# Gated cross-attention and expert layers on eight cores: expert weights in 768 KB loads, routing of batch 0 in the tail, 16-head projections in two sums

## The chip, the cores and the metric

The kernel runs on the eight cores of one Trainium2 chip. Every core does the same program on two of the sixteen batches, with no exchange between cores. The metric is device microseconds (us) of the slowest core, median of the runs. TensorE (PE) multiplies, VectorE (DVE) and ScalarE (ACT) work element by element and can read PSUM, GpSimd (POOL) works in SBUF alone, SyncE (SP) only issues transfers.

## The reference, cut to what matters

```python
x = x + tanh(g_xattn[0]) * L0_xattn(ctx, layernorm(x))   # 8 heads, keys: 1444 context rows + the 100 latents
x = x + tanh(g_ffn[0])   * L0_ffn(layernorm(x))          # three 128x128 matrices, tanh
x = x + tanh(g_xattn[1]) * L1_xattn(layernorm(x), ctx)   # 16 heads, keys: 1444 context rows
x = x + tanh(g_ffn[1])   * L1_ffn(layernorm(x))          # 8 experts, top 2 by rank of the logits, softmax of the two
# attention: softmax(q k^T / 8) v, heads of width 64; expert: rmsnorm(silu(h Wg^T) * (h Wu^T) Wd^T) * gate
# x is 16 x 100 x 128, ctx 16 x 1444 x 128; each of Wg, Wu, Wd is 8 x 512 x 128 (transposed for Wd)
```

## The kernel before

**Jobs and steps.** A core's attention is four jobs: layer 0 for batch 0 and 1, then layer 1 for batch 0 and 1. Query and key matrices are folded ahead into one 128x128 matrix per head (`Amat`), value and output matrices into another (`Mmat`), by twelve "folds" of float32 matmuls. The rows of a job (heads x 100 queries) are cut into tiles of 128: 7 + 7 + 13 + 13 = 40 tiles, one per step. A step `g` does on TensorE the scores of tile `g` against all keys (L698 to L700, float16 high and low halves, three products), the pieces planned ahead of the values, the values of tile `g-3` or `g-4` (L720 to L724), and the pieces planned behind. VectorE finds the row maximum (L1154, in layer 1 L1156), does its events, the low half of the probabilities of the tile before (`prob_lo`, L1131) and the reciprocal of the row sum (L1139 to L1144). ScalarE does the exponential (L922), moves the values out (`ZT`, L878 or L880) and makes the high half (L900, and the few columns of L904). SP turns both halves by a transposing transfer (L464); `Phi` and `Plo` have two buffers, so L904 and L1131 of a tile wait for the transposes of the tile two before.

**The order is written by hand.** `PROLOGUE`, `FIRST[step]`, `LAST[step]` and `TAIL` are lists of pieces; each engine walks the same lists and works in order, with semaphores between them. All pieces share one PSUM bank (`side`), so a piece on TensorE waits for `piece_done` of the piece before it. The pieces: `T` transposes of x, `Q` the folded queries of four heads, `X` transposes of the context of batch 1, `fold`, `O` the sum over heads of `ZT` and `Mmat` added to x (8 heads in layer 0, 16 in layer 1), `F`, `H`, `R`, `Y` small products; `stats`, `apply`, `rank`, `exps`, `route`, `out_rms` are events of the other engines.

**The prologue** (L780 to L803 on TensorE) warms the engine with transposes of the identity (`keep_clock`), turns the latents of batch 0 (`T`), the first context chunk, then computes folds 0 and 1 (which ScalarE copies), turns the second chunk, computes the first `Q`, turns the third chunk and the latents of batch 1. Chunks are normalised by ScalarE (first) and VectorE (`chunk_norm`, second and third). SP loads the raw folds in three parts, the last, of 2 MB, ahead of the first transposes.

**Expert weights** are 24 pieces of 256 KB (8 experts x gate, up, down). ScalarE's queue issues one load per step (`weights`, L883 to L889) into one of four staging buffers in `wraw`, GpSimd scales each and splits it into halves (`w_split`, L562 to L564). The steps are those from 12 on without 16, 18, 19 and 31; a piece is loaded two steps before its split.

**The tail** (`TAIL`, L146) interleaves 16 expert units (8 per batch; `gu` gate and up, `down`), the last four value steps and the projection, norms, router and ranks of batch 1. For batch 0 the same happens inside the steps: `O` of job 2 in step 31, `H`, `R`, then `rank` in steps 35 to 37 (L1087 to L1105, VectorE), `exps` in step 37 (GpSimd), `route` in step 39.

Of the kernel before, what the change touches and what calls it, by code (L numbers as in the profile page):

```python
# [24 lines left out]
P = 128  # L25
# [55 lines left out]

LATENTS, PRE_FFN, PRE_L1, PRE_MOE, MOE_IN, MOE_OUT = range(6)
# [3 lines left out]
PROLOGUE = [("T", 0, LATENTS), ("Q", 0, 0), ("T", 1, LATENTS)]  # L86
# [28 lines left out]
for _b, _q in ((0, (14, 16, 22)), (1, (25, 28, 30))):  # L115
    _s = JOBS[_b].first + JOBS[_b].T + (3 if _b == 0 else 4)
    first(_s, ("O", _b), ("stats", _b, PRE_FFN), ("apply", _b, PRE_FFN))
# [28 lines left out]
TAIL = [("gu", 0), ("down", 0), ("step", NT), ("step", NT + 1), ("gu", 1), ("down", 1), ("step", NT + 2), ("gu", 2), ("down", 2), ("step", NT + 3),  # L146
        ("gu", 3), ("O", 3), ("stats", 1, PRE_MOE), ("down", 3), ("apply", 1, PRE_MOE), ("gu", 4), ("T", 1, PRE_MOE),
# [3 lines left out]
        ("down", 11), ("gu", 12), ("down", 12), ("gu", 13), ("down", 13), ("gu", 14), ("out_rms", 0), ("down", 14), ("gu", 15),  # L151
        ("down", 15), ("gu", 16), ("T", 0, MOE_OUT), ("down", 16), ("Y", 0)]
# [37 lines left out]
SP_WORK[0] += [("turn_back", 0, 0), ("turn_back", 0, 1)]  # L190
# [9 lines left out]
for _n, _g in enumerate([g for g in range(12, NT) if g not in (16, 18, 19, 31)][:WPIECES]):  # L200
    ACT_WORK[_g - 2].append(("weights", _n))
# [38 lines left out]
def flamingo_core(nc, a):  # L240
    ctx = ExitStack()
    with ctx:
# [3 lines left out]
        def sem(name):  # L246
# [59 lines left out]
        wstage = wraw[:, 16:32, :].rearrange("p (n f) c -> p n (f c)", n=4)  # L306
# [67 lines left out]
        def _(sp):  # L374
# [14 lines left out]
            sp.dma_start(wraw[:, 16:48, :], a["folds"][:, 16:48, :]).then_inc(S["fold_in"], 16)  # L389
            sp.dma_start(rest_params[:, :], a["rest_params"]).then_inc(S["rest_params_in"], 16)  # L390

# [17 lines left out]
            def copy_tail(b):  # L409

                if b == 0:
                    sp.wait_ge(S["normed"], 2)
# [20 lines left out]
            def copy_tail(b):  # L433

                if b == 0:
                    sp.wait_ge(S["normed"], 2)
# [29 lines left out]
            turns = {f.__name__: f for f in (turn_back, load_turned, copy_tail, stack)}  # L466
# [10 lines left out]
        def _(pool):  # L477
# [77 lines left out]
            def w_split(n):  # L555
                e, k, s = n // 3, n % 3, n % 4
# [4 lines left out]
                pool.wait_ge(S[f"wstage_{s}"], 16 * (n // 4 + 1))  # L561
                plink(g_.tensor_scalar(wstage[:, s, :], wstage[:, s, :], WSCALE, 1.0, ALU.mult, ALU.mult))  # L562
                plink(g_.tensor_copy(wThi[:, e, k, :], wstage[:, s, :]))  # L563
                g_.tensor_tensor(wTlo[:, e, k, :], wstage[:, s, :], wThi[:, e, k, :],  # L564
                                 ALU.subtract).then_inc(S["w_split"], 1)
# [53 lines left out]
        def _(pe):  # L619
# [20 lines left out]
            def piece(e):  # L640
# [3 lines left out]
                if kind == "T" and e[2] == MOE_OUT:  # L644
                    if e[1]:
                        keep_clock(8)
                    pe.wait_ge(S["acc_ready"], E * (e[1] + 1))
                    last = tr(side[:, 0:NQ], acc[:NQ, e[1], :], ident[:NQ, :NQ])
                elif kind == "T":
                    pe.wait_ge(S["xq_ready"], APPLY[e[1:]] + 1 if e[2] else 1)  # L650
                    last = tr(side[:, 0:NQ], xq[:NQ, e[1], :], ident[:NQ, :NQ])
                elif kind == "Q":
                    job = JOBS[e[1]]
                    for s in range(GROUP):
                        last = mm(side[:, s * NQ:(s + 1) * NQ], Amat[:, job.head0 + e[2] * GROUP + s, :],
                                  latT(job.batch), start=True, stop=True)
                elif kind == "X":
                    pe.wait_ge(S["normed_b1"], e[2] + 1)
                    last = turn_context(side, e[1], e[2])
                elif kind == "O":  # L660
                    job = JOBS[e[1]]
                    pe.wait_ge(S["zt_done"], job.first + job.T)
                    for h in range(job.heads):
                        last = mm(side[:NQ, 0:C], ZT[:, h * NQ:(h + 1) * NQ], Mmat[:, job.head0 + h, :],  # L664
                                  start=(h == 0), stop=(h == job.heads - 1))
# [115 lines left out]
            keep_clock(32)  # L781
            pe.wait_ge(S["zeros_ready"], 1)

            def first_context(k):
                if k:
                    pe.wait_ge(S["normed"], k)
                else:
                    pe.wait_ge(S["normed_first"], 1)
                turn_context(banks[:, 4 + k, :], 0, k).then_inc(S["xt_turned"], 1)
# [3 lines left out]
            pe.wait_ge(S["first_fold_in"], 16)  # L793
            for n in range(FIRST_FOLDS):
                fold(n, banks[:, n, :]).then_inc(S["fold_ready"], 1)
            first_context(1)
            keep_clock(5, 3)
            pe.wait_ge(S["fold_done"], FIRST_FOLDS)
            piece(PROLOGUE[1])
            first_context(2)  # L800
            piece(PROLOGUE[2])
# [13 lines left out]
        def _(act):  # L815
# [53 lines left out]
            def turned_values(n):  # L869
# [5 lines left out]
                elif t == 0:  # L875
                    act.wait_ge(S["piece_ready"], PIECE["O", job.index - 1] + 1)
# [86 lines left out]
            for n in range(FIRST_FOLDS):  # L963
                act.wait_ge(S["fold_ready"], n + 1)
                copy_fold(n, banks[:, n, :]).then_inc(S["fold_done"], 1)
            first_context(1)
            piece(PROLOGUE[1])
            first_context(2)
            piece(PROLOGUE[2])
# [16 lines left out]
        def _(dve):  # L986
# [359 lines left out]
```

## Time and profile before

| | |
|---|---|
| median of 3 runs | 274.7 us (274.58 to 277.2) |
| the profiled execution's own time | 274.25 us |
| its span, core 7 (the slowest; eight cores 263.2 to 272.5 us) | 272.5 us |
| busy on core 7: TensorE | 242.0 us (89%) |
| VectorE | 225.4 us (83%) |
| ScalarE | 190.4 us (70%) |
| GpSimd | 143.2 us (53%) |

The span goes from the first to the last instruction of a core; 1.75 us of the execution's time lie around it. Engines overlap, so busy shares don't add up, and TensorE's matmuls are pipelined, so that its share is not the share of its peak. A row of the timeline gives start, duration, engine, line, operation, output and inputs, and in brackets how long the engine was idle before it and what ended that. The granted clock is TensorE's, as a share of 2.4 GHz.

### The profile page before, as it was taken

How to read it: one execution, taken by the hardware profiler on the slowest of the kernel's cores; microseconds unless marked ns; L12 is line 12 of the kernel's file. 1: busy time of each engine (PE TensorE's matmuls, PEld its weight loads, DVE VectorE, ACT ScalarE, POOL GpSimd, SP SyncE). 2: the span in 40 equal slices, each digit the busy share in tenths (PEclk: the TensorE clock that was granted, in tenths of full speed). 3: DMA queues.
4: the chain of work that ended last, by engine and by line, in shares of the span. 5: the costliest groups of instructions: out<-in, count | busy, mean ns of one | idle time of the engine just before them, and what ended most of it. 6: DMA issues, size and time to landing. Idle time of an engine off the chain costs nothing.

```text
span 272.5 us, 7064 instructions; the slowest of 8 cores (263.2 to 272.5 us)
## 1 busy us (share of the span) xinstructions
PE 242.0 (89%) x2769; PEld 194.4 (71%) x2769; DVE 225.4 (83%) x423; ACT 190.4 (70%) x369; POOL 143.2 (53%) x159
## 2 busy tenths in 40 slices
PE   7798588989978899998989999889898878999984
PEld 7675366867766678686767877587676578999983
DVE  2948999998989989889888897958999974369994
ACT  1546787759967769877689695865787783436683
POOL 4705424950184997034999294306799490024543
PEclk9869999999999999999999999979999997999998
DMA  6599999988899999999999999898999984000000
GB/s 171 178 271 253 233 205 171 170 165 151 159 200 207 234 204 124 208 172 178 261 174 239 174 232 179 172 173 185 196 252 204 210 182 78 2 2 4 4 2 15
DMA packets 128762, 44.93 MB, mean 165 GB/s; under 512 B 123734, under 2 KB 124378, under 8 KB 128602
## 3 DMA queue, kind: packets, MB, share of 16 engines
q1 hardware_dynamic: 124986, 37.93, 76.3%
q10 hardware_dynamic: 3744, 6.56, 10.5%
q8 instruction: 22, 0.36, 0.6%
q14 instruction: 10, 0.08, 0.2%
HBM read 13.63 MB, written 0.10 MB: 50 GB/s over the span
## 4 chain that ended last, share of the span: by engine, by line
PE 37%; DVE 28%; ACT 11%; issue 9%; DMA 6%; POOL 4%; SPq 3%; POOLq 0%; DVEq 0%; ACTq 0%
DVE Plo L1131 13%; PE banks L664 5%; PE banks L698 4%; PE banks L624 4%; PE banks L720 4%; PE banks L700 4%; PE banks L699 4%; PE banks L722 3%; PE banks L721 3%; SPq L464 3%; ACT Phi L900 3%; DMA pt_first<-Plo 2%; DMA pt_first<-Phi 2%; ACT prob L922 2%; DVE mx L1154 2%
## 5 line engine op out<-in xcount | busy, mean ns | idle before, releaser
L900 ACT ACTIVATE Phi<-prob,rinv 128x1444 f16<-128x1444 f32 (+3 forms) x40 | 61.1, 1528 | 29.7 <-DVE rinv L1144 29.7
L1131 DVE SCALAR_TENSOR_TENSOR Plo<-prob,rinv,Phi 128x1444 f16<-128x1444 f32 (+3 forms) x40 | 80.1, 2003 | 0.8 <-DMA pt_first<-Plo 0.6
L922 ACT ACTIVATE prob<-banks,negm 128x772 f32<-128x772 f32 (+3 forms) x54 | 62.8, 1165 | 9.4 <-DVE negm L1156 5.3
L698 PE MATMUL banks<-XThi,QThi 128*128 128x512 f16 (+4 forms) x134 | 47.1, 352 | 6.4 <-ACT prob L922 5.5
L1156 DVE TENSOR_REDUCE negm<-banks 128x1 f32<-128x1444 f32 (+1 forms) x26 | 43.0, 1655 | 5.1 <-PE banks L700 4.8
L700 PE MATMUL banks<-XThi,QTlo 128*128 128x512 f16 (+4 forms) x134 | 46.8, 349 | 0.0
L699 PE MATMUL banks<-XTlo,QThi 128*128 128x512 f16 (+4 forms) x134 | 46.8, 349 | 0.0
L564 POOL TENSOR_TENSOR space<-wraw,space 128x512 f16<-128x512 f32 x24 | 36.1, 1503 | 2.0
L720 PE MATMUL banks<-pt_first,Xhi 128*128 128x128 f16 (+2 forms) x185 | 30.2, 217 | 3.7 <-ACT ZT L880 3.7
L506 POOL TENSOR_TENSOR xrstd<-xvar,minus_half 100x1 f32<-100x1 f32 (+1 forms) x10 | 11.0, 1101 | 41.7 <-DVE xvar L1019 35.5
L722 PE MATMUL banks<-pt_first,Xlo 128*128 128x128 f16 (+2 forms) x185 | 30.3, 217 | 0.0
L721 PE MATMUL banks<-pt_first,Xhi 128*128 128x128 f16 (+2 forms) x185 | 30.2, 217 | 0.0
L698 PEld LDWEIGHTS banks<-XThi,QThi 128*128 128x128 f16 (+2 forms) x134 | 13.1, 98 | 18.8 <-ACT prob L922 5.7
L1154 DVE TENSOR_REDUCE mx<-banks 128x1 f32<-128x772 f32 (+1 forms) x28 | 25.6, 948 | 0.5 <-PE banks L700 0.3
L562 POOL TENSOR_SCALAR wraw<-wraw 128x512 f32<-128x512 f32 x24 | 20.3, 845 | 9.4 <-DMA wraw<-in_experts 9.4
L563 POOL CAST space<-wraw 128x512 f16<-128x512 f32 x24 | 21.7, 905 | 1.6
L720 PEld LDWEIGHTS banks<-pt_first,Xhi 128*128 128x128 f16 x185 | 18.0, 100 | 5.4 <-ACT ZT L880 4.7
L594 POOL TENSOR_TENSOR coef<-coef,minus_half 100x1 f32<-100x1 f32 x16 | 8.8, 553 | 24.7 <-ACT coef L952 24.7
L700 PEld LDWEIGHTS banks<-XThi,QTlo 128*128 128x128 f16 (+2 forms) x134 | 13.1, 98 | 11.9
L699 PEld LDWEIGHTS banks<-XTlo,QThi 128*128 128x128 f16 (+2 forms) x134 | 13.2, 98 | 9.6
L755 PE MATMUL banks<-hThi,space 128*128 128x100 f16 x128 | 18.3, 209 | 0.0
L756 PE MATMUL banks<-hTlo,space 128*128 128x100 f16 x128 | 18.3, 208 | 0.0
(195 smaller groups left out, 723.9 us busy)
## 6 DMA issues: line engine op xcount, KB each, us to landing
wraw<-in_experts ACTq DMA_DIRECT2D x24, 256.0 KB, 3.8
wraw<-in_folds SPq DMA_DIRECT2D x1, 2048.0 KB, 14.1
space<-in_ctx_T SPq DMA_DIRECT2D x2, 722.0 KB, 5.6
wraw<-in_folds SPq DMA_DIRECT2D x2, 512.0 KB, 6.9
rest_params<-in_rest_params SPq DMA_DIRECT2D x1, 708.0 KB, 16.2
space<-in_ctx_main SPq DMA_DIRECT2D x1, 704.0 KB
pt_first<-Phi SPq DMA_TRANSPOSE x22, 4.3
pt_first<-Plo SPq DMA_TRANSPOSE x22, 4.5
```

What stands on the lines that cost most here:

```text
L564: g_.tensor_tensor(wTlo[:, e, k, :], wstage[:, s, :], wThi[:, e, k, :], ALU.subtract).then_inc(S["w_split"], 1)
L698: mm(out, qh, XThi[:, b, s], start=True, stop=False)
L699: mm(out, qh, XTlo[:, b, s], start=False, stop=False)
L700: last = mm(out, ql, XThi[:, b, s], start=False, stop=True)
L720: mm(out, xh, ph, start=(kt == 0), stop=False)
L721: mm(out, xh, pl, start=False, stop=False)
L722: mm(out, xl, ph, start=False, stop=False)
L900: fn(Phi[:r, h, 0:keys], prob[:r, h, 0:keys], ACT.Copy, scale=rinv[:r, h:h + 1]).then_inc(S["hi_ready"], 1)
L922: fn(prob[:r, h, key:key + width], flat[:r, base:base + width], ACT.Exp, bias=negm[:r, h:h + 1], accum_out=lsum[:r, h, part:part + 1]).the ...
L1131: v.scalar_tensor_tensor(out=Plo[:r, h, cols], in0=prob[:r, h, cols], scalar=rinv[:r, h:h + 1], in1=Phi[:r, h, cols], op0=ALU.mult, op1=AL ...
L1154: v.reduce_max(mx[:r, h, part:part + 1], scores, AX.X).then_inc(S["max_ready"], 1)
L1156: v.reduce_max(negm[:r, h:h + 1], scores, AX.X, negate=True).then_inc(S["negm_ready"], 1)
```

## The change

- The 24 loads become 8, one per expert (`k p f -> p k f`), issued two steps before the expert's first split. Staging: experts 0, 2, 4, 6 in `wraw[16:28]`, 1, 3, 5 in the end of `space`, 7 in `wraw[28:40]`. A load waits until the expert two before it is wholly split. The splits stay 24 and keep their steps. The first SiLU (ScalarE) now waits for all 24, since `wraw[28:40]` overlaps the tail's buffers.
- `rank`, `exps`, `route` of batch 0 move out of steps 35 to 39 into the tail, between its first units.
- `O` of jobs 2 and 3 is two sums of 8 heads: the first half in step 29 (job 2) and step 38 (job 3), the second where the whole was.
- Prologue: folds 0 and 1 come before all else on TensorE; both latents' `T` come before `Q`; fold 0 is copied by VectorE, fold 1 by ScalarE; the second chunk is normalised by GpSimd in two operations; the 2 MB fold load is issued on SP behind the transposes of the first context.
- In the tail `out_rms`, `T`, `Y` of batch 0 come two units earlier.

```diff
+O_PARTS = (1, 1, 2, 2)
-PROLOGUE = [("T", 0, LATENTS), ("Q", 0, 0), ("T", 1, LATENTS)]
+PROLOGUE = [("T", 0, LATENTS), ("T", 1, LATENTS), ("Q", 0, 0)]
+first(29, ("O", 2, 0))
+last(38, ("O", 3, 0))
-first(_s, ("O", 2), ("stats", 0, PRE_MOE), ("apply", 0, PRE_MOE))
+first(_s, ("O", 2, 1), ("stats", 0, PRE_MOE), ("apply", 0, PRE_MOE))
-for _part in range(3):
-    last(_s + 4 + _part, ("rank", 0, _part))
-last(_s + 6, ("exps", 0, 0), ("exps", 0, 1))
-last(_s + 8, ("route", 0))
-TAIL = [("gu", 0), ("down", 0), ("step", NT), ("step", NT + 1), ("gu", 1), ("down", 1), ("step", NT + 2), ("gu", 2), ("down", 2), ("step", NT + 3),
-        ("gu", 3), ("O", 3), ("stats", 1, PRE_MOE), ("down", 3), ...
+TAIL = [("gu", 0), ("down", 0), ("rank", 0, 0), ("step", NT), ("rank", 0, 1), ("step", NT + 1), ("rank", 0, 2), ("gu", 1), ("down", 1),
+        ("exps", 0, 0), ("step", NT + 2), ("exps", 0, 1), ("gu", 2), ("down", 2), ("route", 0), ("step", NT + 3),
+        ("gu", 3), ("O", 3, 1), ("stats", 1, PRE_MOE), ("down", 3), ...
-        ("down", 11), ("gu", 12), ("down", 12), ("gu", 13), ("down", 13), ("gu", 14), ("out_rms", 0), ("down", 14), ("gu", 15),
-        ("down", 15), ("gu", 16), ("T", 0, MOE_OUT), ("down", 16), ("Y", 0)]
+        ("down", 11), ("gu", 12), ("down", 12), ("out_rms", 0), ("gu", 13), ("down", 13), ("T", 0, MOE_OUT), ("gu", 14), ("down", 14), ("Y", 0),
+        ("gu", 15), ("down", 15), ("gu", 16), ("down", 16)]
-SP_WORK[0] += [("turn_back", 0, 0), ("turn_back", 0, 1)]
+SP_WORK[0] += [("turn_back", 0, 0), ("turn_back", 0, 1), ("load_folds",)]
+SPLIT_STEPS = [g for g in range(12, NT) if g not in (16, 18, 19, 31)][:WPIECES]
+for _e in range(E):
+    ACT_WORK[SPLIT_STEPS[3 * _e] - 2].append(("weights", _e))
...
             g_.tensor_tensor(lat_shift[:, :], lnl_b_col, lnm_b_col, ALU.subtract).then_inc(S["lat_shift_ready"], 1)
+            pool.wait_ge(S["ctx_rstd"], 2)
+            plink(g_.tensor_tensor(rows, raw[0][:, lo:hi, :], mv[:, lo:hi, 0:1].to_broadcast(shape), ALU.subtract))
             ctx_power(2, *CHUNKS[2])
+            g_.tensor_tensor(rows, rows, rstd_k[:, lo:hi].unsqueeze(2).to_broadcast(shape), ALU.mult).then_inc(S["normed_mid"], 1)
...
-            keep_clock(32)
+            keep_clock(34)
+            pe.wait_ge(S["first_fold_in"], 16)
+            for n in range(FIRST_FOLDS):
+                fold(n, banks[:, n, :]).then_inc(S["fold_ready"], 1)
+            piece(PROLOGUE[0])
+            first_context(0)
+            piece(PROLOGUE[1])
+            keep_clock(4, 3)
+            pe.wait_ge(S["fold_done"], FIRST_FOLDS)
+            piece(PROLOGUE[2])
             first_context(1)
             first_context(2)
...
+            def weights(e):
+                s = stage_of(e)
+                if e == 0:
+                    act.wait_ge(S["piece_ready"], PIECE["fold", 7] + 1)
+                elif e == 1:
+                    act.wait_ge(S["x_lo"], 2)
+                elif e == E - 1:
+                    act.wait_ge(S["piece_ready"], PIECE["fold", 11] + 1)
+                else:
+                    act.wait_ge(S["w_split"], 3 * (e - 1))
+                act.dma_start(stages[s], a["experts"][e].rearrange("k p f -> p k f")).then_inc(S[f"stage_{s}"], 16)
...
             def gate_up(u):
                 act_halves(u - 1)
+                if u == 0:
+                    act.wait_ge(S["w_split"], WPIECES)
```

## Rows read from the trace of the kernel before

**Rows 1.** Cores: span and mean granted clock, three of eight

```profile
core 2: 263.2 us, clock 0.997
...
core 6: 271.1 us, clock 0.992
core 7: 272.5 us, clock 0.972
```

**Rows 2.** Windows of core 7: busy (instructions) by engine, PEclk, DMA share, GB/s

```profile
10.00:15.00 5.00, 4.85 (x27) 4.32 (x28) 4.22 (x18) 3.06 (x7) 2.48 (x7) 0.64 0.95 275
```

**Rows 3.** Timeline of core 7, the prologue

```profile
1.91 6.67 PE L635 MATMUL banks<-ident 128*128 128x128 f32 x32 [1.91 <-POOL ident L492]
...
9.28 0.60 DVE L1272 TENSOR_SCALAR xq<-x,xmv,xsm 100x128 f32<-100x128 f32 x2
...
18.73 0.31 PE L651 MATMUL banks<-ident,xq 100*128 100x100 f32 x1 [0.35 <-DVE QTlo L1063]
...
19.41 0.43 ACT L845 ACTIVATE XThi<-banks,lat_shift,norm_params 128x100 f16<-128x100 f32 x1
...
20.06 1.95 DVE L1154 TENSOR_REDUCE mx<-banks 128x1 f32<-128x772 f32 x2 [0.34 <-PE banks L700]
```

**Rows 4.** Timeline of core 2, the prologue

```profile
8.39 0.60 DVE L1272 TENSOR_SCALAR xq<-x,xmv,xsm 100x128 f32<-100x128 f32 x2
...
10.12 1.71 PE L624 MATMUL banks<-wraw 64*128 64x128 f32 x16
...
16.36 1.94 DVE L1154 TENSOR_REDUCE mx<-banks 128x1 f32<-128x772 f32 x2 [0.76 <-PE banks L700]
```

**Rows 5.** Timeline of core 6, VectorE: first maximum; projection of job 2

```profile
15.59 1.94 DVE L1154 TENSOR_REDUCE mx<-banks 128x1 f32<-128x772 f32 x2 [0.76 <-PE banks L700]
...
182.41 0.29 DVE L1066 TENSOR_TENSOR x<-banks,x 100x128 f32<-100x128 f32 x1 [1.39 <-PE banks L664]
```

**Rows 6.** Timeline of core 7, projection of job 2 in step 31

```profile
178.37 5.38 PE L664 MATMUL banks<-Mmat,ZT 128*100 128x128 f32 x32 [1.95 <-ACT ZT L880]
...
183.78 0.29 DVE L1066 TENSOR_TENSOR x<-banks,x 100x128 f32<-100x128 f32 x1 [3.06 <-PE banks L664]
```

**Rows 7.** Timeline of core 7, VectorE: steps 35 to 39 and the first unit

```profile
204.15 0.87 DVE L1091 TENSOR_TENSOR route<-route,rest_params 100x8 f32<-100x8 f32 x1
...
205.81 1.66 DVE L1156 TENSOR_REDUCE negm<-banks 128x1 f32<-128x1444 f32 x1
...
210.62 1.66 DVE L1156 TENSOR_REDUCE negm<-banks 128x1 f32<-128x1444 f32 x1
...
214.90 1.66 DVE L1156 TENSOR_REDUCE negm<-banks 128x1 f32<-128x1444 f32 x1
...
218.44 1.63 DVE L1156 TENSOR_REDUCE negm<-banks 64x1 f32<-64x1444 f32 x1
...
230.50 0.58 DVE L1194 TENSOR_TENSOR QTlo<-wraw,QThi 128x400 f16<-128x400 f32 x1 [2.33 <-ACT QThi L937]
```

**Rows 8.** The page's part 6, transfers: count, size of each, median us to landing

```profile
wraw<-in_experts ACTq DMA_DIRECT2D x24, 256.0 KB, 3.8
```

**Rows 9.** Timelines of ScalarE in step 13, core 7 then core 6

```profile
98.54 0.31 ACT L904 ACTIVATE Plo<-prob,rinv 32x16 f16<-32x16 f32 x1 [0.19 <-DMA pt_first<-Plo]
...
98.81 0.31 ACT L904 ACTIVATE Plo<-prob,rinv 32x16 f16<-32x16 f32 x1 [1.85 <-DMA pt_first<-Plo]
```

**Rows 10.** Waits of core 7: us in total, times, longest us

```profile
ACT Plo L904 <- DMA pt_first<-Plo: 3.4, 4, 1.4
```

**Rows 11.** Timelines of core 7, GpSimd (`exps`, last split), then ScalarE (first SiLU)

```profile
215.07 2.00 POOL L580 TENSOR_TENSOR route<-euler,route 100x4 f32<-100x4 f32 x2 [3.58 <-DVE route L1105]
...
223.33 1.15 POOL L564 TENSOR_TENSOR space<-wraw,space 128x512 f16<-128x512 f32 x1
...
225.44 0.50 ACT L943 ACTIVATE wraw<-banks 128x400 f32<-128x400 f32 x1
```

**Rows 12.** Chain that ended last, core 7: start, us, what

```profile
236.61 3.54 PE banks L664 x32
```

More of the change, by code:

```diff
@@ L116 @@
     _s = JOBS[_b].first + JOBS[_b].T + (3 if _b == 0 else 4)
-    first(_s, ("O", _b), ("stats", _b, PRE_FFN), ("apply", _b, PRE_FFN))
+    first(_s, ("O", _b, 0), ("stats", _b, PRE_FFN), ("apply", _b, PRE_FFN))
     last(_s, ("T", _b, PRE_FFN))
@@ L199 @@
 ACT_WORK = [[] for _ in range(NT)]
-for _n, _g in enumerate([g for g in range(12, NT) if g not in (16, 18, 19, 31)][:WPIECES]):
-    ACT_WORK[_g - 2].append(("weights", _n))
+SPLIT_STEPS = [g for g in range(12, NT) if g not in (16, 18, 19, 31)][:WPIECES]
+for _e in range(E):
+    ACT_WORK[SPLIT_STEPS[3 * _e] - 2].append(("weights", _e))
 NORM_COLS = 4 + 5
@@ L305, in flamingo_core @@
         PThi, PTlo = ([pt_first[:, n, w, :] for n in range(2)] + [pt_third[:, w, :], pt_fourth[:, w, :]] for w in range(2))
-        wstage = wraw[:, 16:32, :].rearrange("p (n f) c -> p n (f c)", n=4)
+        stages = [w.rearrange("p (n f) -> p n f", n=3) for w in (
+            wraw[:, 16:28, :].rearrange("p n c -> p (n c)"), space[:, E * 3 * FF - 3 * FF:E * 3 * FF],
+            wraw[:, 28:40, :].rearrange("p n c -> p (n c)"))]
         wsm = sb("wsm", [P, 5, C])
@@ L366, in fold_members, with stage_of @@
             return dst, scale, [(half(wraw[:, left + h // 2, :], h), half(wraw[:, right + h // 2, :], h)) for h in heads]
+        def stage_of(e):
+            return 2 if e == E - 1 else e % 2
         def latT(b):
@@ L388, in _, with load_folds @@
             sp.dma_start(wrT[:, :], a["router"]).then_inc(S["small_in"], 16)
-            sp.dma_start(wraw[:, 16:48, :], a["folds"][:, 16:48, :]).then_inc(S["fold_in"], 16)
             sp.dma_start(rest_params[:, :], a["rest_params"]).then_inc(S["rest_params_in"], 16)
+            def load_folds():
+                sp.dma_start(wraw[:, 16:48, :], a["folds"][:, 16:48, :]).then_inc(S["fold_in"], 16)
             def turn_back(b, part):
@@ L411, in copy_tail @@
                 if b == 0:
-                    sp.wait_ge(S["normed"], 2)
+                    sp.wait_ge(S["normed"], 1)
                 else:
@@ L435, in copy_tail @@
                 if b == 0:
-                    sp.wait_ge(S["normed"], 2)
+                    sp.wait_ge(S["normed"], 1)
                 else:
@@ L464, in turn_prob @@
                     sp.dma_start_transpose(out, rows[:r, h, 0:blocks * P]).then_inc(S[f"{name}{slot}"], 16)
-            turns = {f.__name__: f for f in (turn_back, load_turned, copy_tail, stack)}
+            turns = {f.__name__: f for f in (turn_back, load_turned, copy_tail, stack, load_folds)}
             for n in range(NT):
@@ L555, in w_split @@
             def w_split(n):
-                e, k, s = n // 3, n % 3, n % 4
+                e, k = divmod(n, 3)
+                s = stage_of(e)
+                stage = stages[s][:, k, :]
                 if n == 0:
@@ L560, in w_split @@
                     pool.wait_ge(S["v_ready"], JOBS[3].first)
[L561 to L564, printed above, removed]
+                pool.wait_ge(S[f"stage_{s}"], 16 * (e // 2 + 1 if s < 2 else 1))
+                plink(g_.tensor_scalar(stage, stage, WSCALE, 1.0, ALU.mult, ALU.mult))
+                plink(g_.tensor_copy(wThi[:, e, k, :], stage))
+                g_.tensor_tensor(wTlo[:, e, k, :], stage, wThi[:, e, k, :],
                                  ALU.subtract).then_inc(S["w_split"], 1)
@@ L601, in _ @@
             g_.tensor_tensor(lat_shift[:, :], lnl_b_col, lnm_b_col, ALU.subtract).then_inc(S["lat_shift_ready"], 1)
+            lo, hi = CHUNKS[1]
+            rows, shape = norm[0][:, lo:hi, :], [P, hi - lo, C]
+            pool.wait_ge(S["ctx_rstd"], 2)
+            plink(g_.tensor_tensor(rows, raw[0][:, lo:hi, :], mv[:, lo:hi, 0:1].to_broadcast(shape), ALU.subtract))
             ctx_power(2, *CHUNKS[2])
+            g_.tensor_tensor(rows, rows, rstd_k[:, lo:hi].unsqueeze(2).to_broadcast(shape), ALU.mult).then_inc(S["normed_mid"], 1)
             latents_lo(0)
@@ L661, in piece @@
                     job = JOBS[e[1]]
-                    pe.wait_ge(S["zt_done"], job.first + job.T)
-                    for h in range(job.heads):
+                    share = job.heads // O_PARTS[e[1]]
+                    heads = range(e[2] * share, (e[2] + 1) * share)
+                    pe.wait_ge(S["zt_done"], job.first + -(-heads.stop * NQ // P))
+                    for h in heads:
                         last = mm(side[:NQ, 0:C], ZT[:, h * NQ:(h + 1) * NQ], Mmat[:, job.head0 + h, :],
-                                  start=(h == 0), stop=(h == job.heads - 1))
+                                  start=(h == heads[0]), stop=(h == heads[-1]))
                 elif kind == "fold":
@@ L780, in _ @@
             pe.wait_ge(S["ident_ready"], 1)
-            keep_clock(32)
+            keep_clock(34)
+            pe.wait_ge(S["first_fold_in"], 16)
+            for n in range(FIRST_FOLDS):
+                fold(n, banks[:, n, :]).then_inc(S["fold_ready"], 1)
             pe.wait_ge(S["zeros_ready"], 1)
             def first_context(k):
[L785 to L788, printed above, removed]
+                pe.wait_ge(S[("normed_first", "normed_mid", "normed")[k]], 1)
                 turn_context(banks[:, 4 + k, :], 0, k).then_inc(S["xt_turned"], 1)
@@ L875, in turned_values @@
                 elif t == 0:
-                    act.wait_ge(S["piece_ready"], PIECE["O", job.index - 1] + 1)
+                    act.wait_ge(S["piece_ready"], PIECE["O", job.index - 1, O_PARTS[job.index - 1] - 1] + 1)
                 if job.lat:
@@ L962, in _ @@
             first_context(0)
-            for n in range(FIRST_FOLDS):
-                act.wait_ge(S["fold_ready"], n + 1)
-                copy_fold(n, banks[:, n, :]).then_inc(S["fold_done"], 1)
+            act.wait_ge(S["fold_ready"], 2)
+            copy_fold(1, banks[:, 1, :]).then_inc(S["fold_done"], 1)
+            piece(PROLOGUE[1])
+            piece(PROLOGUE[2])
             first_context(1)
-            piece(PROLOGUE[1])
             first_context(2)
-            piece(PROLOGUE[2])
             fn(gt[:, :], gin, ACT.Tanh).then_inc(S["gates_tanh"], 1)
@@ L1274, in _ @@
             last.then_inc(S["xq_ready"], 1)
+            dst, scale, _ = fold_members(0)
+            dve.wait_ge(S["fold_ready"], 1)
+            v.tensor_scalar(dst, banks[:, 0, :].rearrange("p (s c) -> p s c", c=P), scale, None, ALU.mult).then_inc(S["fold_done"], 1)
             dve.wait_ge(S["ctx_2"], 32)
```

23 lines of the change are left out of this document (5 added, 18 removed).

## The prediction

> **What bounds the kernel now.** I read the cores first [rows 1]: core 7 ends last at 272.5 us, core 6 at 271.1, core 2, doing the same work, at 263.2. So a gain on core 7 counts only down to core 6. The granted clock says where one difference begins: core 7 has a mean of 0.972, and its window from 10 to 15 us shows 0.64 [rows 2], between the engine's two levels, 1.2 and 2.4 GHz. There TensorE had just stood idle: its warm-up ends at 1.91 + 6.67 = 8.58 [rows 3], and the latents that it turns next are ready only at 9.28 + 0.60 = 9.88. Core 7 starts its first maximum at 20.06, core 2 at 16.36, core 6 at 15.59 [rows 3 to 5].
>
> The timelines of VectorE come next, since it is behind nearly every wait of the steps. It does a step's maximum and low half back to back. In step 31 it stands 3.06 us for the projection of 16 heads, 32 float32 matmuls that take TensorE 5.38 us there at half clock, after 1.95 us of idle [rows 6]; the same sum takes 3.54 in the tail at full clock [rows 12]. Core 6 waits 1.39 us there [rows 5]. The ranks stand between two maxima [rows 7]: a step with no rank takes 218.44 - 214.90 = 3.54 us, those with rank 1 and rank 2 take 4.81 and 4.28. Last the waits for transfers: ScalarE's L904 waits for transposes, 3.4 us over core 7, 1.4 at most at once [rows 10], and up to 1.85 on core 6 where one large load, of 722 KB, runs beside the transposes [rows 9].
>
> The sum goes by the profiled execution, 274.25 us with a span of 272.5, so 1.75 around it. The median of the runs, 274.7, is 0.45 above. I add 2.2 to a span.
>
> **(a) Prologue.** The warm-up grows to 34 transposes, 34 x 6.67/32 = 7.1 us, so to 9.0 on core 7. The folds follow at once, 1.71 at full clock [rows 4], to 10.7: the engine no longer waits for the latents (9.88). From there the work is the old one without the folds. On core 2 the latents are ready at 8.99 and the first maximum comes at 16.36: 7.4, less 1.71, is 5.7. The second latents' `T` now stands ahead of `Q`; with ScalarE's copy that is 19.41 + 0.43 - 18.73 = 1.1 at most [rows 3]. So the first maximum comes at 10.7 + 5.7 + 1.1, about 17.4-17.5, on every core: 2.6 earlier on core 7, 1.8 later on core 6. GpSimd's two operations on the second chunk, which I have no row for, lie behind `Q` and its copies; the 2 MB load moves behind the first transposes and is first wanted in step 6. Both at 0 while that cover lasts; a late chunk would cost its lateness once.
>
> How much is carried on? By step 13 core 6 stands where core 7 does (98.81 against 98.54 [rows 9]), though it began 4.5 us earlier, so nothing; core 2's early start and early end speak for all. I take a third: core 7 -0.9 (0 to -2.6), core 6 +0.6 (0 to +1.8).
>
> **(b) First half of job 2's projection in step 29.** In step 31 sixteen matmuls are left, 1.8 us at full clock (half of 3.54). VectorE's wait of 3.06 on core 7 and 1.39 on core 6 goes; an add with its hand-over, 0.29 us and a little [rows 6], taken as 0.35, comes in step 29. The 1.8 us of TensorE in step 29 lie beside the maximum and low half, on which it waits anyway; uncovered they cost 1.8. Core 7 -2.7, core 6 -1.0.
>
> **(c) Ranks out of the steps.** Rank 0 holds the next maximum for 205.81 - 204.15 = 1.66; ranks 1 and 2 lengthen their steps by 4.81 - 3.54 = 1.27 and 4.28 - 3.54 = 0.74 [rows 7]. Together 3.67. In the tail the same chains stand on VectorE between the first product and `alo` of unit 0. In the old order the last `Plo` lay there too, and 2.33 us of idle behind it. 3.67 - 2.33 = 1.3 is not covered, and rank 0 now stands ahead of that last `Plo`. TensorE is busy with the values of the last tiles meanwhile; I take 0.9 of the 1.3 as lost. Net -2.8 (0, if the steps are paced by something else, to -3.67).
>
> GpSimd loses `exps` there, 3.58 us of waiting and 2.00 of work [rows 11]. This pays for the new wait of the first SiLU for all splits: the last split would end at 224.48 - 5.58 = 218.9, the SiLU, now at 225.44, moves to 219.5-220 by what (a) to (c) save. Behind that wait are unit 0 and, in ScalarE's order, the values of the last tiles. A tie by half a microsecond; 0, and up to +2 if a split is a little late.
>
> **(d) Job 3's projection in two.** The half that leaves the tail is -1.8 at full clock [rows 12]; the half in step 38 costs TensorE as much, partly beside VectorE's work: +1.1. Net -0.7 (-1.8 to +0.3 with a second add). `out_rms`, `T` and `Y` two units earlier, beside the units: 0.
>
> **(e) Loads of 768 KB.** Same bytes, 8 issues for 24. The present loads land in 3.8 us each [rows 8] and the waits of L904 are 3.4 us on core 7; if all of them are theirs and went, -3.4. The nearest row for a large load is the 722 KB one: beside it L904 waited 1.85 on core 6 and 0.19 on core 7 [rows 9]. Eight loads at 1.85 against the 3.4 lost today would be 14.8 - 3.4 = +11.4. I take +1.0: 0.55 a load, nearer to core 7's row, as a wait can only cost what L904's slack of a step leaves. By the Trainium skill, "DMA: Bandwidth & Descriptors", section "Queues, rings and completion order", each DMA engine takes turns between the queue rows that have work, a packet at a time; by that a load on ScalarE's queue slows the transposes on SP's for as long as it lasts. No row shows packets or turns; by the rule the time would be that of the first rival, 280.8, by core 7's row the 270.4 of the sum.
>
> **The sum.** Core 6: 271.1 + 0.6 - 1.0 - 2.8 - 0.7 + 1.0 = 268.2. Core 7: 272.5 - 0.9 - 2.7 - 2.8 - 0.7 + 1.0 = 266.4. Core 6 sets the end: 268.2 + 2.2 = 270.4.
>
> **Rivals.** *Large loads stall ScalarE* (other side): at each of eight loads L904 waits core 6's 1.85, so +11.4 in place of +1.0: 270.4 + 10.4 = 280.8, slower. For: [rows 9], core 6. Against: core 7, the same load, 0.19. It decides from where the loads cost 7.0 more than I take, (277.45 - 270.4 = 7.05) / 8 = 0.9 more a load, so about 1.4 each. Chance 0.11.
>
> *Loads cost something*: some 1.0 us a load, 8.4 - 3.4 = +5.0 for +1.0: 274.4, no change. Chance 0.15.
>
> *The steps don't use what VectorE is given*: (c) is worth 0, as TensorE or the transposes pace steps 35 to 38. 270.4 + 2.8 = 273.2, no change. For: TensorE is busy 89% of the span, more than VectorE's 83%. Against: the intervals of rows 7 lengthen by just what the ranks take. Chance 0.12.
>
> *The prologue doesn't do what it says*: the clock still falls, core 7 keeps 20.06 and loses its 0.9, 267.3, still under core 6. The time stays at 270.4, so it is inside the forecast.
>
> **How the numbers follow.** The forecast has 0.62. About 1% is what a measurement of this kernel can tell from no change: 2.75 us, so faster is under 271.95 and slower over 277.45. Faster 0.62; same 0.15 + 0.12 = 0.27; slower 0.11. The forecast's own range is 266.8 to 272.6: on core 6 the good ends of (a), (c) and (d) are worth 0.6 + 0.9 + 1.1 = 2.6 more and loads at nothing 1.0; the bad ends of (a) and (d) cost 1.2 + 1.0 = 2.2. The whole range takes in the two cases of no change and, above 274.4, most of the late split's 2: to 276.0. Below, it has 1.3 of today's transfer waits gone as well: 265.5. What is left out is the slow case, 0.11, and some in a hundred at either end.
>
> **What would show it.** (a) A granted clock near 1 on all cores from 10 to 15 us, and first maxima within a microsecond of 17.4. (b) VectorE's wait ahead of the add of step 31 under 0.5 us. (c) Intervals between the maxima of steps 35 to 38 near 3.6. (d) The tail's projection at 1.8. (e) L904's waits for transposes in total near 4.4 on each core, none over 1.5; the last split's end ahead of the first SiLU. The prediction is wrong where L904 waits at every load, where the first SiLU is released by GpSimd, or where maxima still lie 4.3 to 4.8 apart in steps 35 to 38.

## The result, and the profile after

The changed kernel is slower. Beside the kernel before on the same chip it takes 1.0226 times as long, interval 1.0162 to 1.0291; that ratio leaves out the two of its four runs in which cores of one die had a lower granted clock (289.9 and 290.5 us). Forecast were 270.4 us, range 265.5 to 276.0. The profiled execution took 279.68 us, its span is 278.0. The ratio makes 1.0226 x 274.7 = 280.9, the number of the first rival, 280.8; how far its mechanism held is said below.

Cores, span and mean granted clock, three of eight, to set beside [rows 1]:

```profile
core 2: 276.3 us, clock 0.975
...
core 6: 278.0 us, clock 0.969
core 7: 274.4 us, clock 0.975
```

Core 6 sets the end, as forecast, but 7 us later than before in place of 3 earlier. (5.6 of the 7 are lost by the low half of tile 12, before the first of the stalls shown here, see (a) below; so the means over the cores carry the argument, and core 6 shows the mechanism.) The page's list of transfers has five loads into `wraw` and three into `space`:

```profile
wraw<-in_experts ACTq DMA_DIRECT2D x5, 768.0 KB, 6.2
space<-in_experts ACTq DMA_DIRECT2D x3, 768.0 KB, 6.0
```

Three times the bytes land in 6 us for 3.8 [rows 8]. What it does beside them shows in the waits of core 6 (total us, times, longest us); L926 is ScalarE's L904 of before, L1154 is VectorE's low half:

```profile
ACT Plo L926 <- DMA pt_first<-Plo: 10.1, 4, 4.4
DVE Plo L1154 <- DMA pt_first<-Plo: 5.1, 2, 2.7
...
ACT Plo L926 <- DMA first_raw<-Plo: 2.7, 1, 2.7
DVE Plo L1154 <- DMA first_raw<-Plo: 1.5, 1, 1.5
```

Where they are, in the timeline of ScalarE on core 6, beside the loads of steps 13, 25, 32 and 35:

```profile
105.21 0.31 ACT L926 ACTIVATE Plo<-prob,rinv 32x16 f16<-32x16 f32 x1 [4.40 <-DMA pt_first<-Plo]
...
165.20 0.35 ACT L926 ACTIVATE Plo<-prob,rinv 128x72 f16<-128x72 f32 x1 [3.07 <-DMA pt_first<-Plo]
...
200.95 0.35 ACT L926 ACTIVATE Plo<-prob,rinv 128x72 f16<-128x72 f32 x1 [2.70 <-DMA first_raw<-Plo]
...
215.67 0.35 ACT L926 ACTIVATE Plo<-prob,rinv 128x72 f16<-128x72 f32 x1 [2.33 <-DMA pt_first<-Plo]
```

On this core four of eight loads hold ScalarE for 2.3 to 4.4 us; its row of before that is nearest had 1.85 [rows 9]. The last of the four has its load issued at 207.56. The summaries of SyncE's transposes on core 6, first those issued at 202.0 and 203.5, then those issued at 207.0 and 208.9, show what it waits for (the last line of each, landing: least, median, most):

```profile
L475 SPq DMA_TRANSPOSE wraw<-Phi x1: 1417/1417/1417, 202.0 to 202.0; - x1
L475 SPq DMA_TRANSPOSE wraw<-Plo x1: 1650/1650/1650, 203.5 to 203.5; - x1
...
DMA to landing us min/median/max: 3.6/3.8/4.0
...
L475 SPq DMA_TRANSPOSE pt_first<-Plo x1: 1793/1793/1793, 207.0 to 207.0; - x1
L475 SPq DMA_TRANSPOSE first_raw<-Phi x1: 4555/4555/4555, 208.9 to 208.9; - x1
...
DMA to landing us min/median/max: 7.9/8.3/8.6
```

The second pair takes twice as long beside the load, 8.3 us for 3.8, and one issue holds SyncE for 4.56 us in place of 1.42, so that the next transpose starts later too. Beside the four loads that stall, transposes of core 6 land after up to 12.3 (with the 722 KB load as well), 9.0, 9.1 and 8.6 us; beside the other four, of steps 10, 19, 22 and 28, after up to 8.6, 7.5, 7.4 and 5.9. Why the 8.6 of step 10 hold nobody is not shown.

So that all cores count, and not one alone, the table gives means over the eight cores: the start of the first low half (L1131 before), then the time from one low half to the next, summed over the steps named, then from the last low half to the core's end. Worked out from the starts in the timelines, us; differences in the text are taken before rounding:

```
                first  1-6   13-15  25-27  28-30  35-37   38    39   to end  mean end
before          25.4  34.1   16.5   14.8   15.3   14.4   3.6   6.4   45.2    268.2
changed         25.9  35.0   17.7   15.5   14.1   15.6   5.7   6.7   42.1    272.9
small loads     25.5  33.9   15.9   14.7   13.6   13.2   5.2   6.7   42.5    264.6
fold early      25.7  35.1   17.8   15.8   14.0   15.8   5.7   6.7   42.1    272.8
before + large  24.5  35.3   17.9   15.5   14.9   16.5   3.7   6.3   45.0    273.3
both back       25.5  33.5   15.9   14.5   13.8   13.7   5.3   6.7   42.3    265.2
three at once   25.4  35.5   18.2   15.5   14.8   16.5   5.6   6.7   42.3    274.5
three spread    25.5  36.0   16.5   14.9   13.9   13.1   5.3   6.7   42.7    267.8
two and one     25.5  36.4   19.1   14.1   14.4   13.3   5.7   6.7   43.3    272.2
large, moved    25.5  35.3   16.2   15.5   16.7   12.2   5.5   6.7   42.9    271.8
half ahead      25.4  35.1   16.0   15.4   13.8   14.4   4.9   6.7   43.1    268.6
tail whole      25.9  34.6   16.1   15.3   13.3   13.0   4.1   6.8   44.8    267.4
step 31 whole   25.5  34.7   15.8   15.0   15.2   13.4   5.2   6.7   42.7    267.3
ranks in steps  25.6  34.9   15.9   15.2   13.8   14.7   5.1   6.1   43.3    268.2
```

Where kernels are alike, a column scatters by up to 0.8 us, the way to the end by up to 1.2, and steps 1 to 6 by up to 3.

### The profile page after: what moved, and what is told of

It is laid out like the page before. It is cut to its first block, busy times and chain, and to the rows that moved or that the text cites. A ratio compares the mean times of both kernels' runs of the same rounds, so it can differ in the third digit from the quotient of the medians.

```text
span 278.0 us, 7053 instructions; the slowest of 8 cores (266.4 to 278.0 us)
## 1 busy us (share of the span) xinstructions
PE 241.6 (87%) x2770; PEld 193.2 (70%) x2770; DVE 222.7 (80%) x422; ACT 190.1 (68%) x368; POOL 146.8 (53%) x161
## 4 chain that ended last, share of the span: by engine, by line
PE 40%; DMA 19%; DVE 12%; SPq 9%; ACT 9%; issue 5%; POOL 4%; POOLq 0%; DVEq 0%; ACTq 0%
SPq L475 7%; DMA wraw<-Phi 6%; DMA pt_first<-Phi 5%; PE banks L740 5%; PE banks L741 5%; PE banks L742 5%; PE banks L718 5%; PE banks L719 4%; PE banks L720 4%; PE banks L642 3%; DVE Plo L1154 3%; PE banks L684 3%; DMA pt_first<-Plo 3%; DMA wraw<-Plo 3%; ACT prob L944 3%
## 5 line engine op out<-in xcount | busy, mean ns | idle before, releaser
L1154 DVE SCALAR_TENSOR_TENSOR Plo<-prob,rinv,Phi 128x1444 f16<-128x1444 f32 (+3 forms) x40 | 78.2, 1954 | 7.2 <-DMA pt_first<-Plo 5.1
L719 PE MATMUL banks<-XTlo,QThi 128*128 128x512 f16 (+4 forms) x134 | 47.4, 354 | 0.0
L740 PE MATMUL banks<-pt_first,Xhi 128*128 128x128 f16 (+2 forms) x185 | 31.6, 222 | 8.2 <-ACT ZT L897 4.8
L741 PE MATMUL banks<-pt_first,Xhi 128*128 128x128 f16 (+2 forms) x185 | 31.5, 222 | 0.0
L742 PE MATMUL banks<-pt_first,Xlo 128*128 128x128 f16 (+2 forms) x185 | 31.5, 222 | 0.0
L1177 DVE TENSOR_REDUCE mx<-banks 128x1 f32<-128x772 f32 (+1 forms) x28 | 25.9, 951 | 2.7 <-PE banks L720 2.4
L718 PEld LDWEIGHTS banks<-XThi,QThi 128*128 128x128 f16 (+2 forms) x134 | 13.2, 99 | 19.6 <-ACT prob L944 5.2
L740 PEld LDWEIGHTS banks<-pt_first,Xhi 128*128 128x128 f16 x185 | 18.5, 103 | 10.2 <-ACT ZT L897 5.4
L926 ACT ACTIVATE Plo<-prob,rinv 128x72 f16<-128x72 f32 (+3 forms) x40 | 13.0, 326 | 13.1 <-DMA pt_first<-Plo 10.1
L720 PEld LDWEIGHTS banks<-XThi,QTlo 128*128 128x128 f16 (+2 forms) x134 | 13.2, 99 | 12.2 <-issue 0.3
L577 POOL TENSOR_TENSOR space<-wraw,space 128x512 f16<-128x512 f32 x15 | 20.3, 1350 | 1.3
L719 PEld LDWEIGHTS banks<-XTlo,QThi 128*128 128x128 f16 (+2 forms) x134 | 13.3, 99 | 9.6 <-issue 0.3
L575 POOL TENSOR_SCALAR wraw<-wraw 128x512 f32<-128x512 f32 x15 | 16.4, 1095 | 6.7 <-DMA wraw<-in_experts 6.7
L741 PEld LDWEIGHTS banks<-pt_first,Xhi 128*128 128x128 f16 x185 | 18.4, 103 | 0.2
L742 PEld LDWEIGHTS banks<-pt_first,Xlo 128*128 128x128 f16 x185 | 18.5, 103 | 0.0
```

What stands on the lines that cost most here:

```text
L577: g_.tensor_tensor(wTlo[:, e, k, :], stage, wThi[:, e, k, :], ALU.subtract).then_inc(S["w_split"], 1)
L718: mm(out, qh, XThi[:, b, s], start=True, stop=False)
L719: mm(out, qh, XTlo[:, b, s], start=False, stop=False)
L720: last = mm(out, ql, XThi[:, b, s], start=False, stop=True)
L740: mm(out, xh, ph, start=(kt == 0), stop=False)
L741: mm(out, xh, pl, start=False, stop=False)
```

## The experiments

Ratios are to the kernel before, measured beside it. Two theories stood first: A, the large loads; B, the 2 MB fold load, which now stands ahead of the first transposes of the probabilities. B had this in the timeline of SyncE on core 6, and a wait of 3.37 us of TensorE for the first low half:

```profile
23.59 0.58 SPq L401 DMA_DIRECT2D wraw<-in_folds  x1
24.39 7.47 SPq L475 DMA_TRANSPOSE pt_first<-Phi  x1
```

**Small loads.**

```diff
-for _e in range(E):
-    ACT_WORK[SPLIT_STEPS[3 * _e] - 2].append(("weights", _e))
+for _n in range(WPIECES):
+    ACT_WORK[SPLIT_STEPS[_n] - 2].append(("weights", _n))
```

(staging, waits and the first SiLU's wait as before too)

> The changed kernel with the expert weights again in 24 loads of 256 KB, all else of the change kept. Theory A (a 768 KB load stretches the transposes beside it, and ScalarE and VectorE wait for them: 10.1 us of waits of ScalarE's Plo copy on core 6 of the changed kernel against 6.3 before, 10.3 against 2.2 on core 2): these waits fall to 2 to 6 us a core and the time to about 273.5. Theory B (the loss is the 2 MB fold load, which now stands ahead of the first transposes of the probabilities): the time stays within 1 us of the changed kernel's 279.7.

0.983, 0.969 to 0.996. From 1.023 that is 4%, more than the 2.2% that A gave it; the interval is wide, and two kernels below with 256 KB a step make it some 3.4% (0.988 and 0.989). The rest of the change is a gain. Over the eight cores ScalarE's waits for transposes fall from 10.3 to 4.1 us a core and VectorE's from 5.8 to 1.9. In the waits of core 6 (L914 is ScalarE's copy, L1140 the low half) ScalarE's for `pt_first` fall from 10.1 to 3.9 us, 1.3 at most:

```profile
ACT Plo L914 <- DMA pt_first<-Plo: 3.9, 5, 1.3
DVE Plo L1140 <- DMA pt_first<-Plo: 1.6, 3, 0.7
```

**Fold load early.**

```diff
-SP_WORK[0] += [("turn_back", 0, 0), ("turn_back", 0, 1), ("load_folds",)]
+SP_WORK[0] += [("turn_back", 0, 0), ("turn_back", 0, 1)]
+            sp.dma_start(wraw[:, 16:48, :], a["folds"][:, 16:48, :]).then_inc(S["fold_in"], 16)
             sp.dma_start(rest_params[:, :], a["rest_params"])...
```

> The changed kernel with the 2 MB fold load issued where it was, ahead of the transposes of the first context. Theory A: SyncE's first transpose of Phi, 7.5 us long on core 6 of the changed kernel, gets short, the first tiles' values come some 2 to 3 us earlier, but four stalls of 2 to 4 us beside the large loads stay: about 277. Theory B: the whole loss goes, 274 or less.

1.011, 1.004 to 1.019. B falls as the cause: the kernel is still slower, and its table row is that of the changed kernel. The ratio is 1.1% lower, but its interval overlaps that of the changed kernel, and the columns show no gain (mean end 272.8 against 272.9, steps 1 to 6 35.1 against 35.0): what TensorE waits less in steps 2 and 3 comes in steps 4 and 5. Whether the 1.1% is more than noise stays open; with small loads the same edit gains nothing (below).

**The large loads alone**, on the kernel before.

> The kernel before with the 768 KB loads alone. Theory A: ScalarE's waits for transposes rise to about 10 us a core, the time to about 280. Theory B: no change, within 1 us of 274.7.

1.017, 1.008 to 1.026, so the loads by themselves make a slower kernel. Steps 13 to 15, 25 to 27 and 35 to 37 rise by 1.4, 0.7 and 2.2 us.

**Both back**: small loads and early fold load.

> The changed kernel with the 24 small loads and the early fold load: prologue order, the two-part projections and the ranks in the tail are left. If A and B each explain their part: about 270.5, near the time that was predicted for the whole change. If the loss lies in the ranks, the projections or the prologue, it stays at 276 or more.

0.988, 0.983 to 0.993, 3.4 us under the 274.7 of before, where 4.3 were forecast for the whole change. From the small loads alone it doesn't differ beyond the intervals.

Next, what about a large load it is: its amount, its form, or the new staging. **Three at once**:

```diff
-    ACT_WORK[SPLIT_STEPS[3 * _e] - 2].append(("weights", _e))
+    for _k in range(3):
+        ACT_WORK[SPLIT_STEPS[3 * _e] - 2].append(("weights", _e, _k))
-    act.dma_start(stages[s], a["experts"][e].rearrange("k p f -> p k f"))...
+    act.dma_start(stages[s][:, k, :], a["experts"][e, k])...
```

> The changed kernel with each 768 KB load cut into three of 256 KB, all three issued one behind the other in the same step as the large one. Theory A1 (it is the amount that meets the transposes of one step that stalls ScalarE and VectorE): as the changed kernel, about 280, with steps 13, 25 and 35 at 8.0, 6.1 and 6.9 us (mean over the cores, between the low halves of two tiles). Theory A2 (it is the one large transfer, with its three blocks to a partition, that is slow): as the small loads, about 272, the three steps at 5.7 to 6.7, 4.6 and 4.8 to 5.3.

1.023, 1.008 to 1.038: as the changed kernel, in the columns too.

**Three spread**: the same with `SPLIT_STEPS[3 * _e + _k] - 2`.

> The same three loads of 256 KB for each expert, with the changed kernel's staging buffers and its wait of the first SiLU for all splits, but one load a step, two steps before its split. Theory A1: about 272, stalls of steps 13, 25 and 35 gone. Theory A3 (it is the new staging, its waits or the SiLU wait): about 280 as the changed kernel.

0.989, 0.984 to 0.994. Same pieces, staging and SiLU wait, one piece a step: the loss is gone. It is the amount that meets one step's transposes. Over the eight cores ScalarE's waits fall from 8.6 to 5.5 us a core and VectorE's from 4.3 to 2.1; one core of the spread kernel still has waits of 3.0. ScalarE's waits on core 0, where the fall is large, three at once:

```profile
ACT Plo L927 <- DMA pt_first<-Plo: 7.2, 4, 3.9
ACT Plo L927 <- DMA wraw<-Plo: 3.2, 1, 3.2
```

and spread:

```profile
ACT Plo L927 <- DMA pt_first<-Plo: 2.7, 5, 1.0
ACT Plo L927 <- DMA first_raw<-Plo: 1.2, 1, 1.2
```

**Two and one**: pieces 0 and 1 in the old step, piece 2 a step later.

```diff
+        ACT_WORK[SPLIT_STEPS[3 * _e] - 2 + _k // 2].append(("weights", _e, _k))
```

> The changed kernel's staging with 512 KB of each expert issued where the large load was and 256 KB one step later. Steps 13, 25 and 35 cost 1.9, 1.5 and 2.1 us over the small loads with 768 KB at once. Theory A1 with a threshold (the transposes' two buffers cover one load of 256 KB and a little): each costs 0.3 to 1.2, the time is 274 to 277. Rival (any load over 256 KB costs alike): 280 as the changed kernel.

1.000, 0.994 to 1.005, between the two. 512 KB cost nothing in steps 25 to 27 and 35 to 37 (14.1 and 13.3), where 768 KB cost 0.8 and 2.4 over small loads (the 0.8 is what is left of a step 25 of 6.1 us for 4.6, half of which the next two give back), but 3.2 in steps 13 to 15, where the 722 KB load of the turned context runs as well; 0.3 to 1.2 had been expected in each. This fits a threshold that counts all loads beside the transposes. It doesn't explain why two and one cost more in steps 13 to 15 than the whole load at once (19.1 against 17.7), so no threshold is pinned down here.

**Large loads moved.**

```diff
-    ACT_WORK[SPLIT_STEPS[3 * _e] - 2].append(("weights", _e))
+    ACT_WORK[{1: 14, 4: 26, 7: 29}.get(_e, SPLIT_STEPS[3 * _e] - 2)].append(("weights", _e))
```

> The changed kernel with three of the eight 768 KB loads in other steps, all else kept: expert 1's in step 14 for 13, expert 4's in 26 for 25, expert 7's in 29 for 35. Theory P (what a large load costs is set by what the step leaves: step 13 has the 722 KB load of the turned context in its transposes as well, 25 and 35 are short steps): steps 13 and 35 fall to 5.7 to 6.7 and 4.8 to 5.3 us, the steps that take the loads rise by less than 1 us each, the time is about 276. Rival Q (a large load costs its bytes wherever it stands): what steps 13, 25 and 35 lose, 14, 26 and 29 gain; the time stays at 280.

1.009, 1.004 to 1.014. Both theories are half right. Out of step 13, away from the other large load, the load costs nothing (16.2 against 15.9), though VectorE still waits 1.1 to 2.6 us for a transpose there: the steps beside it give it back. From 25 to 26 its cost only moves: 15.5 both times. From 35 to 29 the stall goes along: 35 to 37 fall by 3.5, 28 to 30 rise by 2.6, expert 5's load being a step ahead there.

The rest of the change, each on the kernel with small loads. **Job 2's projection whole in step 31** (`O_PARTS` 1 for job 2):

> The small loads (all else of the change) with job 2's projection whole in step 31 again. Theory (b) of the prediction: step 30 (the interval that holds the add) rises from 4.6 to about 6.2 us, step 28 or 29 falls by 0.3 or less, the time rises by 1.0 to 1.7 us. Rival: the wait goes over to the transposes or to TensorE in the next steps and the time stays.

0.999, 0.994 to 1.003; steps 28 to 30 take 15.2 for 13.6. The split of this sum is worth 1.6 us by the columns; the ratio says 1.1%, 3 us, against both back.

**Job 3's projection whole in the tail** (`O_PARTS` 1 for job 3):

> The small loads (all else of the change) with job 3's projection whole in the tail again. Theory: TensorE is the bound of step 38 and of the tail's start alike, so the half that leaves the tail comes back in step 38: step 38 falls from 5.15 to 3.7 us, the stretch from the last low half to the end rises by 1.8, the time changes by less than 1 us. The prediction had 0.7 us of gain from the split.

Its times are too few for a ratio. Step 38 falls by 1.1 to 4.1 us, and the way to the end rises by 2.2; on the cores that keep TensorE's clock there it rises from 42.1 to 44.2, by 2.1. So the split gains 1.0 to 1.2 by these columns, where 0.7 was forecast, no more than the way to the end scatters.

**Half ahead of the values** in step 38:

```diff
-last(38, ("O", 3, 0))
+first(38, ("O", 3, 0))
```

> The small loads (all else of the change), with the first half of job 3's projection ahead of the values of step 38 in place of behind them. Theory: VectorE's step 38, 5.15 us now against 3.61 before the change, is longer because the sum and its add stand between the values and the scores of step 39; ahead of the values the sum lies beside the maximum, so step 38 falls to about 3.7 and the time by 1.4, to about 271. Rival: TensorE is the bound of that step wherever the sixteen matmuls stand; step 38 keeps about 5.1.

0.994, 0.988 to 1.000: no gain, and step 38 keeps 4.9 of 5.2. The rival holds. TensorE has no hole in that step of core 6 of the changed kernel: scores to 221.6, values to 223.6, then the sum, then the scores that VectorE waits for.

```profile
223.57 1.94 PE L684 MATMUL banks<-Mmat,ZT 128*100 128x128 f32 x16
...
225.44 0.40 PE L718 MATMUL banks<-XThi,QThi 128*64 128x512 f16 x1
```

**Ranks in the steps again.**

> The small loads (all else of the change), with ranks, exps and route of batch 0 back in steps 35 to 39. The prediction's step: steps 35 to 37 are 2.8 to 3.7 us longer in sum. The rival, from the intervals of the runs so far (14.39 us in steps 35 to 37 before, 13.26 with small loads): only about 1.1 longer there, and step 39 is 0.4 shorter, so the time rises by some 0.7.

0.999, 0.995 to 1.004. The columns give 1.4 more in steps 35 to 37, 0.6 less in step 39, 0.8 more to the end: 1.6 us. The times say more, 1.7, 1.2 and 1.0% against small loads, both back and three spread, though half ahead, at 0.994, is only 0.5% off. Columns and ratios alike make the move a gain, more than the 0.7 expected here; 1.6 or the 2.8 of the prediction stays open.

## Why the prediction was wrong

**(e) failed, by its size.** The sum took +1.0 us, 0.55 a load, "nearer to core 7's row, as a wait can only cost what L904's slack of a step leaves". Against small loads the columns put the changed kernel 1.9 (steps 13 to 15), 0.8 (25 to 27) and 2.4 us (35 to 37) higher, 5.1 in these three places and 6.4 over steps 13 to 37. (The mean end lies 8.3 later, but 1.8 of that come ahead of step 13, where three spread, without the stalls, is as late.) On the kernel before the loads alone cost 4.6 us, in steps 13 to 37 as in the ratio. The time is that of the slowest core and lost more, 280.9 against 270.0 to 271.8 with small loads, as the stalls differ from core to core: steps 35 to 37 take 11.2 us on core 4 and 18.9 on core 5. The bound of +11.4 held, and the rival built on core 6's 1.85 gave the time, in part by luck. Its picture, a wait at each of eight loads, was only half right: on core 6 four loads stall, each for more than 1.85, the others for 0.3 or nothing; on the other cores the waits in these four places go from 0.6 to 4.7 (core 4 has only three of them). The slip in the argument is that slack was counted on ScalarE. What runs out is the cover of the transposes: two buffers let a low half be turned a step late, and a transpose that lands after 8 us in place of 4 in a step of 4 to 5 us is later than that. VectorE then waits as well, 5.8 us a core over the eight, where before it waited 0.4. [rows 9] had two cores in the same step, one with and one without such a wait; it called for the value between them, not for one of them. The trace of before had more: cores 0, 1, 3 and 5 wait there too.

```profile
100.52 0.31 ACT L904 ACTIVATE Plo<-prob,rinv 32x16 f16<-32x16 f32 x1 [2.07 <-DMA pt_first<-Plo]
...
97.37 0.31 ACT L904 ACTIVATE Plo<-prob,rinv 32x16 f16<-32x16 f32 x1 [1.01 <-DMA pt_first<-Plo]
...
99.44 0.31 ACT L904 ACTIVATE Plo<-prob,rinv 32x16 f16<-32x16 f32 x1 [1.45 <-DMA pt_first<-Plo]
...
100.52 0.31 ACT L904 ACTIVATE Plo<-prob,rinv 32x16 f16<-32x16 f32 x1 [1.45 <-DMA pt_first<-Plo]
```

Step 13, from low half to low half, took 6.1 to 9.7 us on the five cores with such a wait and 5.2 to 5.5 on the other three, so 1.3 more in the mean of the eight. Eight loads at that price less the 3.4 are +7.3, an estimate from the trace of before that lies nearer to the 4.6 to 6.4 measured than +1.0 does.

The Trainium skill, "DMA: Bandwidth & Descriptors", section "Queues, rings and completion order", has the engines take turns between queues; by that a load on ScalarE's queue and a transpose on SyncE's stretch each other. The landing times, 3.8 us away from the load and 8.3 beside it, agree. No run here shows the turns themselves.

**(a)** On core 7 the clock stays: 1.00 in the window where it was 0.64 [rows 2].

```profile
10.00:15.00 5.00, 3.43 (x27) 2.66 (x25) 4.49 (x14) 2.85 (x7) 3.54 (x5) 1.00 0.91 276
```

On cores 0, 2, 3 and 4 it doesn't: 0.93, 0.92, 0.86 and 0.82 from 10 to 15 us, 0.72, 0.74, 0.80 and 0.83 from 15 to 20. The step was right for four cores of eight. VectorE's first maximum on core 7:

```profile
17.31 0.95 DVE L1177 TENSOR_REDUCE mx<-banks 128x1 f32<-128x772 f32 x1
18.64 0.96 DVE L1177 TENSOR_REDUCE mx<-banks 128x1 f32<-128x772 f32 x1 [0.38 <-PE banks L720]
```

First maxima lie at 17.2 to 17.4 on the four cores that keep the clock, 17.43 on core 6 among them, and at 17.9 to 18.9 on the others, forecast 17.4. Left out was the third chunk: the second half of that maximum now waits for it and stands apart. The reading behind "a third is carried on" was wrong: 98.81 and 98.54 lie behind core 6's own wait of 1.85, and at the low half of tile 12 core 6 still led core 7 by 3.9 us (90.34 against 94.24) of 4.5. How much the change carries on can't be read from one execution: by the low half of tile 12 core 6 is 5.6 us later than before (95.89 for 90.34), and core 7, whose first low half was 2.4 earlier, 0.9 later; but with small loads, the same prologue, core 6 stands at 90.42. The prologue as a whole gained nothing: 25.9 for 25.4 at the mean first low half, and at that of tile 12 a mean of 92.7 to 95.2 in the twelve kernels with the new prologue against 92.7 and 93.4 in the two with the old.

**(b) right in kind.** The add of step 31 no longer waits, here on core 6, beside 1.39 in [rows 5]:

```profile
188.96 0.29 DVE L1089 TENSOR_TENSOR x<-banks,x 100x128 f32<-100x128 f32 x1
```

1.0 was forecast on core 6 and 2.7 on core 7; over the cores it is 1.6.

**(c) too large where it was placed.** Steps 35 to 37 were to fall by 3.67; with small loads they fall by 1.1 (14.4 to 13.2). The maxima of steps 35 to 38 lie 3.9, 4.9 and 3.9 us apart in the mean, where 3.6 was named. VectorE, freed of the ranks, meets other things: the low half is stretched by GpSimd, whose splits run there now that no `exps` waits, and it waits for transposes. Two low halves of core 6 with small loads, 1.72 us when alone:

```profile
198.31 2.56 DVE L1140 SCALAR_TENSOR_TENSOR Plo<-prob,rinv,Phi 128x1444 f16<-128x1444 f32 x1 [0.51 <-DMA pt_first<-Plo]
...
202.70 2.08 DVE L1140 SCALAR_TENSOR_TENSOR Plo<-prob,rinv,Phi 128x1444 f16<-128x1444 f32 x1
```

That the stretch is GpSimd's is argued from its splits beside it, and wasn't tried alone. The rival "the steps don't use what VectorE is given" was thus half true. The SiLU's wait for all splits cost nothing, as taken: the last ends at 224.26 on core 6, the SiLU starts at 234.26.

**(d)** -1.8 in the tail and +1.1 in step 38 were forecast; +1.1 in step 38 and -2.2 to the end were measured.

Without (e) the sum was 270.4 - 1.0 = 269.4. The kernel with small loads keeps (a) to (d), and its ratio makes 0.983 x 274.7 = 270.0 (266 to 274 by its interval); both back and three spread make 271.3 and 271.8. That this comes out within 1 to 2 us is partly luck. On core 6 the terms were +0.6, -1.0, -2.8 and -0.7; by the columns they are about 0, -1.6, -1.6 and -1.1, so (c) gave less than forecast, (a), (b) and (d) more, and the errors nearly cancel.

## What to carry to other kernels

Fewer and larger transfers are not free where other transfers set the pace: look at how late one transfer of the paced queue may land, and spread the rest so that no step gets more than that. Where a trace of eight cores has eight rows for the same unknown, read them all; if the two at hand lie ten times apart, the sum should not rest on the friendly one. A step from which work is taken gets shorter only down to the next engine's time, so ask for the second-latest wait before crediting the whole.

## What was not expected

The stretch from the last low half to the end took 46.0 us on four cores before and 44.3 to 44.5 on the others; after, it takes 42.1 to 42.2 on all eight. Of the 2.2 us between the shorter ones the projection is the most (2.1, see the projection whole in the tail). The rest is the clock: core 6 of before had a granted clock of 0.66 from 225 to 230 us; the changed kernel holds full clock there, with TensorE idle for 1.9 us ahead of that stretch, against 2.1 on cores 6 and 7 before.

```profile
225.00:230.00 5.00, 5.00 (x69) 5.00 (x67) 2.38 (x3) 1.11 (x3) 0.00 (x0) 0.66 0.31 47
```

```profile
234.00:239.00 5.00, 4.01 (x77) 4.02 (x78) 3.93 (x12) 2.13 (x6) 0.00 (x0) 1.00 0.51 45
```

These are windows of core 6, before and then changed, with the columns of [rows 2]. The length of the idle does not decide it: core 2 of before stood 2.12 us idle there as well and kept 1.00. In other kernels with the changed tail some cores lose the clock again and take 43.7 to 43.8: 25 of 80 cores over the ten kernels that have it, the changed one included, against 7 of 16 over the two with the old tail. So full clock on all eight is luck of one execution, and whether the change helps the clock is not shown.
